# A decoder layer on eight cores: TensorE subtracts three pieces' maxima, the inverse sums come through SBUF, and the second spread stands ahead of the last values

## The chip, the cores and the metric

One Trainium2 chip; the program runs on all 8 of its cores, each with 4 of the 32 sequences. The metric is the time of one execution on the device in microseconds (us), taken at the slowest core; it is the median of several runs. TensorE, VectorE, ScalarE, GpSimd and SyncE each run their own instruction queue in order and meet through semaphores.

## The reference

One layer in three steps with residuals, `x = x + f(layernorm(x))` each time:

```python
x = x + attn(layernorm(x))           # state = retention*state + gamma*outer(v_t, k_t); y_t = (W_static + state) @ q_t
x = x + xattn(layernorm(x), ctx)     # 16 heads of 8: softmax(rope(q) @ rope(k).T / sqrt(8), causal, mask) @ v @ Wo + bo
x = x + ffn(layernorm(x))            # (shared expert + top 2 of 8 routed experts, each silu(x@W1) * (x@W3) @ W2) / 3
```

x is 32 sequences of 64 tokens of 128 features in float32; the experts are 128 to 256 to 128.

## The kernel before, in words

A core holds 256 tokens, as NT = 2 tiles of 128 (`tile(0)`, `tile(1)`, two sequences each). All work is written out once per engine, so the order of the source lines is the order of each engine's queue. There are three stages.

**The first attention, as scans.** `hebbian(n)` (L893) multiplies replicated v by k in PSUM, `scan(n)` (L901) runs the recurrence over a piece of it, both on VectorE. GpSimd multiplies the states by q (`prod`, L386, five instructions after `POOL_READS`), VectorE does the last quarter (`read`, L907), and TensorE projects each product (`project`, L602) as it comes.

**Cross attention.** The scores of a tile lie in four PSUM banks, 16 heads of 64 columns. `PIECES` cuts them into five: pieces 0 and 1 are the halves of tile 0 (128x512), piece 2 the first half of tile 1, pieces 3 and 4 its quarters (128x256). Per piece: `row_max` (L950) and `shift` (L955, scores less their maxima, into `probs`) on VectorE, `exp_piece` (L497) on ScalarE with `q_scale`, `turn_probs` (L689) on TensorE, `turn_piece` (L502, ScalarE) copies the transposed piece to SBUF, `values` (L700) on TensorE. The query's layer norm is folded into `q_scale`, computed by GpSimd from the variances (`mean_var`, L839; L396 to L401). For the row sums, GpSimd adds halves of pieces 0 to 2 twice (`fold_2`, `fold_4`, L408 and L410, three `FOLDED` pieces), VectorE ends them (`sum_up`, L962, and L965 for pieces 3 and 4), inverts (L973) and widens a tile's 16 inverse sums to 128 columns (`widen`, L977). TensorE turns that (`spread_inv`, L708) into `inv_bank`, ScalarE copies the values to SBUF (`raw_values`, L506, `y_raw`) and `divide` (L982) multiplies the two. Then `cross_out` (L721), and the statistics and the normalisation for the last stage (L986 to L990).

**The experts.** Products in a split form: `x_hi`, `w_in_hi` are rounded copies, `x_lo`, `w_in_lo` what is left. ScalarE makes `w_in_hi` (`high_weights`, L477, nine weights e = 0 to 8), GpSimd `w_in_lo` (`low_weights`, L380, e = 0 to 5), VectorE the last three. These conversions are put between the attention's instructions as filler: `HIGH_EARLY`, `HIGH_MIDDLE`, `HIGH_LATE` and `LOW_EARLY` to `LOW_POOL` say which go where. After the last `turn_norm` (L558), ScalarE makes `x_hi` (L527) and VectorE `x_lo` (L995), TensorE computes the gates (L757, L758) and then the experts (`first_hidden`, `hidden` L761, `down` L822) to the end. `keep_busy` (L546) issues products of zeros on TensorE.

Of the kernel before, what the change touches and what calls it, by code (L numbers as in the profile page):

```python
# [7 lines left out]
ALU = mybir.AluOpType  # L8
# [25 lines left out]
FOLDED = 3  # L34
EPS = 1e-5
# [14 lines left out]
BUSY = dict(between_scores=3, before_turns=1, between_cross=1, at_stats=4,  # L50
# [4 lines left out]
LOW_EARLY, LOW_MIDDLE, LOW_FOLDED, LOW_POOL = 1, 2, 4, 6  # L55
# [18 lines left out]
def build(nc, a, out):  # L74
    ctx = ExitStack()
    with ctx:
# [18 lines left out]
        ident = ident_sb[:, :]  # L95
        row_of = sb("row_of", [128, 2, HEADS])
# [62 lines left out]
        eps_hd = sb("eps_hd", [128, NT])  # L159
# [8 lines left out]
        y_raw = sb("y_raw", [128, TOK])  # L168
# [104 lines left out]
        scale_step = sem("scale_step")  # L273
        shifted = sem("shifted")
        probs_done = sem("probs_done")
        probs_turned = sem("probs_turned")
        probsT_done = sem("probsT_done")
        av_mm = sem("av_mm")
        fold_done = sem("fold_done")
        row_sum_done = sem("row_sum_done")  # L280
        y_raw_done = sem("y_raw_done")
# [14 lines left out]
        gate_step = sem("gate_step")  # L296
        h1_mm = sem("h1_mm")
# [52 lines left out]
        def _(pool):  # L350
# [46 lines left out]
            pool.wait_ge(poison_ready, 1)  # L397
            pool.wait_ge(scale_step, 1)
            pool.tensor_tensor(var_eps[1][:, :], eps_hd[:, :], poison[:, :], ALU.add).then_inc(scale_step, 1)
            pool.wait_ge(scale_step, 2)  # L400
            pool.tensor_tensor(q_scale[:, :], var_eps[1][:, :], neg_half[:, :].broadcast_to([128, NT]), ALU.pow).then_inc(rstd_done[1], 1)  # L401
# [3 lines left out]
            for n in range(FOLDED):  # L405
# [4 lines left out]
                pool.tensor_tensor(fold_4[:, n], fold_2[:, n, :, :, 0:SEQ // 4], fold_2[:, n, :, :, SEQ // 4:SEQ // 2], ALU.add).then_inc(fold_done, 1)  # L410
            low_weights(range(LOW_MIDDLE, LOW_FOLDED))
# [3 lines left out]
            low_weights(range(LOW_FOLDED, LOW_POOL))  # L415

            pool.wait_ge(neg_logit_done, 1)
            pool.tensor_tensor(gate_e.ap(), euler[:, :].unsqueeze(2).broadcast_to([128, NT, EXPERTS]), neg_logit.ap(), ALU.pow).then_inc(gate_exp, 1)

        @block.scalar  # L420
        def _(act):
# [70 lines left out]
            def exp_piece(n):  # L492
                j, g0, g1 = PIECES[n]
                if n == 0:
                    act.wait_ge(rstd_done[1], 1)
# [43 lines left out]
        def _(pe):  # L539
# [129 lines left out]
            def score(j):  # L669
# [4 lines left out]
                for pair in ((0, 1), (2, 3)):  # L674
                    for b in range(PER_TILE):
                        at = PER_TILE * j + b
                        for g in pair:
# [3 lines left out]
                            if b == PER_TILE - 1:  # L681
                                m.then_inc(score_mm, 1)
# [489 lines left out]
```

## Time and profile before

| | |
|---|---|
| median of 3 runs (lowest, highest) | 60.73 us (60.62, 61.12) |
| the profiled execution, its own time | 60.74 us |
| its span on the slowest core (core 1; the others 57.9 to 58.7) | 58.8 us |
| busy: TensorE, VectorE, ScalarE, GpSimd | 88%, 71%, 49%, 44% of the span |

The span runs from the first to the last instruction of a core; the rest of the time, 1.94 us, lies around it. A start time in a row counts from the start of core 1's span. Where a row says x2, its duration is from the start of the first to the end of the second, and neighbours on an engine may overlap by some hundredths or a tenth.

### The profile page before, as it was taken

How to read it: one execution, taken by the hardware profiler on the slowest of the kernel's cores; microseconds unless marked ns; L12 is line 12 of the kernel's file. 1: busy time of each engine (PE TensorE's matmuls, PEld its weight loads, DVE VectorE, ACT ScalarE, POOL GpSimd, SP SyncE). 2: the span in 40 equal slices, each digit the busy share in tenths (PEclk: the TensorE clock that was granted, in tenths of full speed). 3: DMA queues.
4: the chain of work that ended last, by engine and by line, in shares of the span. 5: the costliest groups of instructions: out<-in, count | busy, mean ns of one | idle time of the engine just before them, and what ended most of it. 6: DMA issues, size and time to landing. Idle time of an engine off the chain costs nothing.

```text
span 58.8 us, 1257 instructions; the slowest of 8 cores (57.9 to 58.8 us)
## 1 busy us (share of the span) xinstructions
PE 51.5 (88%) x446; PEld 41.3 (70%) x446; DVE 42.0 (71%) x117; ACT 28.6 (49%) x69; POOL 25.9 (44%) x41
## 2 busy tenths in 40 slices
PE   4997699899797989569899689999999999999930
PEld 1331587689686824258586159999999999999920
DVE  0816569999990699999986752499997966844850
ACT  0461343499995972799869864404214124043000
POOL 5605393067988019989970997970000000000000
PEclk9999999999999999999999999999999999999999
DMA  0777899999999810000000000000000000000002
GB/s 0 141 120 205 119 290 341 295 316 306 318 297 370 363 74 0 6 0 0 11 0 0 0 0 0 0 0 0 0 0 11 0 0 0 0 0 0 0 21 68
DMA packets 1896, 5.39 MB, mean 92 GB/s; under 512 B 355, under 2 KB 1123, under 8 KB 1763
## 3 DMA queue, kind: packets, MB, share of 16 engines
q1 hardware_dynamic: 1597, 5.05, 28.6%
q10 hardware_dynamic: 294, 0.28, 2.3%
q8 instruction: 3, 0.05, 0.4%
q14 instruction: 2, 0.02, 0.1%
HBM read 5.20 MB, written 0.13 MB: 91 GB/s over the span
## 4 chain that ended last, share of the span: by engine, by line
PE 50%; DVE 30%; DMA 6%; issue 4%; POOL 4%; ACT 1%; POOLq 0%
PE banks L761 23%; PE banks L822 14%; DMA x<-in_x 6%; PE banks L602 5%; DVE probs L955 5%; DVE smax L950 4%; DVE banks L893 4%; DVE state L901 2%; POOL prod L386 2%; DVE inv_wide L977 2%; POOL rstd L366 2%; DVE stats L835 2%; PE banks L563 1%; PE banks L700 1%; DVE mean_var L839 1%
## 5 line engine op out<-in xcount | busy, mean ns | idle before, releaser
L536 ACT ACTIVATE silu<-banks 128x512 f32<-128x512 f32 x9 | 5.4, 598 | 14.0 <-PE banks L761 14.0
L761 PE MATMUL banks<-x_hi,w_in_hi 128*128 128x256 f32 x36 | 10.9, 303 | 0.0
L761 PE MATMUL banks<-x_hi,w_in_lo 128*128 128x256 f32 x36 | 10.1, 281 | 0.0
L761 PE MATMUL banks<-x_lo,w_in_hi 128*128 128x256 f32 x36 | 10.0, 282 | 0.0
L1036 DVE TENSOR_TENSOR hid<-banks,silu 128x512 f32<-128x512 f32 (+1 forms) x10 | 6.3, 635 | 5.0 <-ACT silu L536 3.7
L822 PE MATMUL banks<-w,hid 128*128 128x128 f32 x72 | 9.4, 275 | 0.0
L822 PEld LDWEIGHTS banks<-w,hid 128*128 128x128 f32 x72 | 8.8, 191 | 0.0
L380 POOL TENSOR_TENSOR w_in_lo<-w_in,w_in_hi 128x512 fp32r<-128x512 f32 x6 | 7.5, 1271 | 0.3 <-ACT w_in_hi L477 0.3
L546 PE MATMUL banks<-const-float32-0.0,zero 128*128 128x512 bf16 x21 | 7.2, 474 | 0.3 <-DVE stats L835 0.3
L761 PEld LDWEIGHTS banks<-x_hi,w_in_hi 128*128 128x128 f32 x36 | 6.8, 189 | 0.1
L761 PEld LDWEIGHTS banks<-x_hi,w_in_lo 128*128 128x128 f32 x36 | 6.8, 189 | 0.0
L761 PEld LDWEIGHTS banks<-x_lo,w_in_hi 128*128 128x128 f32 x36 | 6.7, 188 | 0.0
L386 POOL TENSOR_TENSOR prod<-state,qT 128x256 f32<-128x256 f32 (+1 forms) x5 | 4.6, 945 | 3.3 <-DVE state L901 3.3
L546 PEld LDWEIGHTS banks<-const-float32-0.0,zero 128*128 128x128 bf16 x21 | 2.3, 118 | 4.3 <-issue 2.2
L477 ACT ACTIVATE w_in_hi<-w_in 128x512 fp32r<-128x512 f32 x9 | 5.1, 621 | 0.0
L1051 DVE SCALAR_TENSOR_TENSOR x<-banks,weight,x 128x128 f32<-128x128 f32 x16 | 4.9, 343 | 0.2
L602 PE MATMUL banks<-prod,w_gamma 128*128 128x128 f32 x32 | 4.2, 281 | 0.3 <-POOL prod L386 0.3
L901 DVE TENSOR_TENSOR_SCAN state<-decay,banks 128x256 f32<-128x256 f32 (+1 forms) x6 | 4.4, 760 | 0.0
L602 PEld LDWEIGHTS banks<-prod,w_gamma 128*128 128x128 f32 x32 | 3.8, 191 | 0.8 <-issue 0.7
L366 POOL TENSOR_TENSOR rstd<-var_eps,neg_half 128x1 f32<-128x1 f32 x4 | 2.2, 557 | 4.5 <-DVE var_eps L843 4.4
L497 ACT ACTIVATE probs<-probs,q_scale 128x512 f32<-128x512 f32 (+1 forms) x5 | 3.2, 633 | 2.0 <-POOL q_scale L401 1.5
L689 PE MATMUL banks<-ident,probs 128*128 128x128 f32 x16 | 2.7, 290 | 1.2 <-ACT probs L497 1.2
(133 smaller groups left out, 94.7 us busy)
## 6 DMA issues: line engine op xcount, KB each, us to landing
w_in<-in_w_in SPq DMA_DIRECT2D x3, 768.0 KB, 9.8
w<-in_w SPq DMA_DIRECT2D x1, 1152.0 KB, 15.2
outp<-in_outp SPq DMA_DIRECT2D x1, 704.0 KB, 6.9
kv<-in_kv SPq DMA_DIRECT2D x1, 256.0 KB, 4.8
cross<-in_cross SPq DMA_DIRECT2D x1, 224.0 KB, 7.1
wqkv<-in_wqkv ACTq DMA_DIRECT2D x1, 192.0 KB, 5.0
x<-in_x SPq DMA_DIRECT2D x1, 128.0 KB, 3.3
out<-x SPq DMA_DIRECT2D x2, 64.0 KB, 1.6
```

The costliest lines, as they stand in the source:

```text
L366: pool.tensor_tensor(rstd[s][:, t:t + 1], var_eps[s][:, t:t + 1], neg_half[:, :], ALU.pow).then_inc(rstd_done[s], 1)
L380: pool.tensor_tensor(w_in_lo[:, e], w_in[:, e], w_in_hi[:, e].bitcast(F32), ALU.subtract).then_inc(w_lo_ready, 1)
L386: pool.tensor_tensor(prod[:, r, i0:i1], state[:, r, i0:i1], qT[:, :].unsqueeze(1).broadcast_to([128, i1 - i0, TOK]), ALU.mult).then_inc(po ...
L477: act.activation(w_in_hi[:, e], w_in[:, e], ACT.Copy).then_inc(w_hi_ready, 1)
L536: act.activation(silu[:, e % 2], h1_bank[e % 2].rearrange("q (f n) -> q f n", f=FCH), ACT.Silu).then_inc(silu_done, 1)
L546: mm(dst, zero_bf, zeros, start=True, stop=True, skip_group_check=True)
L602: m = mm(attn_bank[t], w_gamma[:, 2 * r + i, :], prod[:, r, i, tile(t)], start=False, stop=last, skip_group_check=True)
L761: return mm(dst[:, TOK * f:TOK * f + TOK], w[:, e, which, 128 * f:128 * f + 128], x_part[:, :], start=start, stop=stop, skip_group_check=True)
L822: m = mm(down_bank[e % 2][t], hid[:, e % 2, f, tile(t)], w2[:, e, f, :], start=(f == 0), stop=(f == FCH - 1), skip_group_check=True)
L901: dve.tensor_tensor_scan(out, decay[:, 2 * r + i0:2 * r + i1].rearrange("q i b n -> q (i b n)"), rows_of(r, i0, i1), 0.0, ALU.mult, ALU.ad ...
L1036: dve.tensor_tensor(hid[:, e % 2, f], h3_bank[e % 2].rearrange("q (f n) -> q f n", f=FCH)[:, f], silu[:, e % 2, f], ALU.mult).then_inc(hid ...
L1051: dve.scalar_tensor_tensor(x[2][:, t, :], down_bank[e % 2][t], share, x[2][:, t, :], ALU.mult, ALU.add).then_inc(added, 1)
```

## The change

TensorE subtracts the maxima of pieces 0, 3 and 4: a product of `neg_ident` (minus the identity, made once by VectorE at the start) with the maxima, repeated 64 times each, is accumulated on the scores (`shift` on TensorE, line 699 of the new file), and `exp_piece` reads these three from PSUM. VectorE keeps `shift` for pieces 1 and 2, and takes over `turn_piece(1)` from ScalarE. ScalarE no longer copies the values: it copies `inv_bank` to SBUF (`copy_inverse`, `inv_of_value`), and `divide` takes the values from PSUM. TensorE's second `spread_inv` and `cross_residual(1)` stand ahead of `values(4)`. `q_scale` is made per tile, with VectorE scaling the variance (`scale_var`) and GpSimd only taking the power. Two conversions of ScalarE (e = 5, 6) go behind both copies of the inverse; GpSimd's go as 1 (after the folds, and not before the first `widen` is done), 2 and 1 (after the routing weights) where there were 2 and 2. `scan(1)` is put ahead of `hebbian(2)`, and so on. Four products of zeros go.

```diff
+PE_SHIFTS = (0, 3, 4)
+DVE_COPIES = (1,)
-LOW_EARLY, LOW_MIDDLE, LOW_FOLDED, LOW_POOL = 1, 2, 4, 6
+LOW_EARLY, LOW_MIDDLE, LOW_FOLDED, LOW_NORM, LOW_POOL = 1, 2, 3, 5, 6
...
-            pool.wait_ge(q_rot, NT)
-            pool.wait_ge(aggr_done[1], NT)
-            pool.tensor_scalar(eps_hd[:, :], mean_var[1][:, :, 1], EPS, float(HD), ALU.add, ALU.mult).then_inc(scale_step, 1)
...
+            for t in range(NT):
+                pool.wait_ge(var_done[1], t + 1)
+                pool.tensor_tensor(q_scale[:, t:t + 1], var_eps[1][:, t:t + 1], neg_half[:, :], ALU.pow).then_inc(rstd_done[1], 1)
             low_weights(range(LOW_EARLY, LOW_MIDDLE))
...
+            pool.wait_ge(inv_widened, 1)
             low_weights(range(LOW_MIDDLE, LOW_FOLDED))
...
+            pool.wait_ge(weight_ready, 1)
+            low_weights(range(LOW_NORM, LOW_POOL))
...
+            def copy_inverse(j):
+                act.wait_ge(inv_spread, j + 1)
+                act.activation(inv_of_value[:, tile(j)], inv_bank[j], ACT.Copy).then_inc(inv_copied, 1)
...
-            raw_values(0)
+            copy_inverse(0)
+            copy_inverse(1)
             high_weights(range(HIGH_MIDDLE, HIGH_LATE))
-            raw_values(1)
...
+            def shift(n):
+                j, g0, g1 = PIECES[n]
+                pe.wait_ge(neg_ident_ready, 1)
+                pe.wait_ge(max_done, n + 1)
+                for g in range(g0, g1):
+                    m = mm(bank[GROUPS * j + g][:, 0:PER_GROUP * SEQ], neg_ident[:, :], smax[:, j, g].unsqueeze(2).broadcast_to([128, PER_GROUP, SEQ]),
+                           start=False, stop=True, skip_group_check=True)
+                m.then_inc(pe_shifted, 1)
...
-            score(1)
-            pe.wait_ge(shifted, 1)
-            keep_busy(BUSY["before_turns"], bank[1])
+            score(1, ((0, 1), (2, 3)))
+            shift(0)
             turn_probs(0)
             turn_probs(1)
+            shift(3)
+            shift(4)
             pe.wait_ge(biased_done, NT)
             cross_residual(0)
...
             values(3)
+            spread_inv(1)
+            cross_residual(1)
             values(4)
-            cross_residual(1)
-            spread_inv(1)
             cross_out(0)
...
-            for n in range(NP):
-                row_max(n)
-                shift(n)
+            row_max(0)
+            norm_var(1, 1)
+            row_max(1)
+            scale_var(1)
+            shift(1)
+            row_max(2)
+            shift(2)
+            row_max(3)
+            row_max(4)
```

ScalarE from the last copies of the transposed probabilities to `x_hi`, before (`w_in_hi` is the conversion of a weight, L523 loads the table of the next function):

```order
L502 ACTIVATE probsT<-banks 128x256 [waits probs_turned] x2
L506 ACTIVATE y_raw<-banks 128x128 [waits av_mm]
L477 ACTIVATE w_in_hi<-w_in 128x512 [waits loaded_w_in1]
L477 ACTIVATE w_in_hi<-w_in 128x512 [waits loaded_w_in2]
L506 ACTIVATE y_raw<-banks 128x128 [waits av_mm]
L523 ACT_TABLE_LOAD
L523 ACTIVATE table_ready<-neg_half 128x1
L477 ACTIVATE w_in_hi<-w_in 128x512 [waits loaded_w_in2] x2
L527 ACTIVATE x_hi<-banks 128x128 [waits xn_turned2] x2
```

and after:

```order
L513 ACTIVATE probsT<-banks 128x256 [waits probs_turned] x2
L517 ACTIVATE inv_of_value<-banks 128x128 [waits inv_spread] x2
L484 ACTIVATE w_in_hi<-w_in 128x512 [waits loaded_w_in1]
L484 ACTIVATE w_in_hi<-w_in 128x512 [waits loaded_w_in2]
L533 ACT_TABLE_LOAD
L533 ACTIVATE table_ready<-neg_half 128x1
L484 ACTIVATE w_in_hi<-w_in 128x512 [waits loaded_w_in2] x2
L537 ACTIVATE x_hi<-banks 128x128 [waits xn_turned2] x2
```

Two conversions moved from between the two copies to between the second copy and the table load.

GpSimd from the scale of the logits to the folds' end, before:

```order
L396 TENSOR_SCALAR eps_hd<-mean_var 128x2 [waits aggr_done1,q_rot]
L399 TENSOR_TENSOR var_eps<-eps_hd,poison 128x2 [waits scale_step,poison_ready]
L401 TENSOR_TENSOR q_scale<-var_eps,neg_half 128x2 [waits scale_step]
L380 TENSOR_TENSOR w_in_lo<-w_in,w_in_hi 128x512 [waits w_hi_ready]
L408 TENSOR_TENSOR fold<-probs 128x256 [waits probs_done]
...
L410 TENSOR_TENSOR fold<-fold 128x128 [waits fold_done]
L380 TENSOR_TENSOR w_in_lo<-w_in,w_in_hi 128x512 [waits w_hi_ready] x2
```

and after:

```order
L405 TENSOR_TENSOR q_scale<-var_eps,neg_half 128x1 [waits var_done1] x2
L389 TENSOR_TENSOR w_in_lo<-w_in,w_in_hi 128x512 [waits w_hi_ready]
L412 TENSOR_TENSOR fold<-probs 128x256 [waits probs_done]
...
L414 TENSOR_TENSOR fold<-fold 128x128 [waits fold_done]
L389 TENSOR_TENSOR w_in_lo<-w_in,w_in_hi 128x512 [waits w_hi_ready,inv_widened]
```

The two powers, each with a wait of its own on VectorE, stand ahead of the conversion and the folds; after the folds one conversion is left, which waits for the first widened inverse.

TensorE at the end of the cross attention, before (`inv_wide` is the spread, `x_biased` the residual, `vblk` the values):

```order
L708 MATMUL banks<-ident,inv_wide 128x128 [waits probsT_done,inv_widened]
L700 MATMUL banks<-probsT,vblk 32x64 [waits probsT_done]
L700 MATMUL banks<-probsT,vblk 32x64 x3
L700 MATMUL banks<-probsT,vblk 32x64 [waits probsT_done]
L700 MATMUL banks<-probsT,vblk 32x64 x3
L717 MATMUL banks<-ident,x_biased 128x128 [waits probsT_done,shifted]
L708 MATMUL banks<-ident,inv_wide 128x128 [waits probsT_done,inv_widened]
L721 MATMUL banks<-cross,yT 128x128 [waits y_done]
```

and after:

```order
L734 MATMUL banks<-ident,inv_wide 128x128 [waits probsT_done,inv_widened]
L726 MATMUL banks<-probsT,vblk 32x64 [waits probsT_done]
L726 MATMUL banks<-probsT,vblk 32x64 x3
L734 MATMUL banks<-ident,inv_wide 128x128 [waits probsT_done,inv_widened]
L743 MATMUL banks<-ident,x_biased 128x128 [waits probsT_by_dve,probs_done]
L726 MATMUL banks<-probsT,vblk 32x64 [waits probsT_done]
L726 MATMUL banks<-probsT,vblk 32x64 x3
L747 MATMUL banks<-cross,yT 128x128 [waits y_done]
```

The last four values moved behind the second spread and the second residual.

## Rows read from the trace of the kernel before

**Rows 1.** The page: span, and the clock granted to TensorE in 40 slices (tenths)
```profile
span 58.8 us, 1257 instructions; the slowest of 8 cores (57.9 to 58.8 us)
...
PEclk9999999999999999999999999999999999999999
```

**Rows 2.** The chain that ended last, in order of time (start, us, what)
```profile
31.32 0.29 DVE yT L982
...
33.81 0.29 ACT x_hi L527
...
34.87 0.95 PE banks L761 x6
```

**Rows 3.** The timeline (start, us), VectorE, the scans
```profile
12.03 0.67 DVE L893 TENSOR_TENSOR banks<-banks,kT 128x512 f32<-128x512 f32 x1
12.61 1.21 DVE L901 TENSOR_TENSOR_SCAN state<-decay,banks 128x512 f32<-128x512 f32 x1
...
16.07 0.67 DVE L901 TENSOR_TENSOR_SCAN banks<-decay,banks 128x256 f32<-128x256 f32 x1
```

**Rows 4.** The timeline, GpSimd: last product, conversions, folds, one power
```profile
16.50 0.73 POOL L386 TENSOR_TENSOR prod<-state,qT 128x256 f32<-128x256 f32 x1
...
23.03 1.27 POOL L380 TENSOR_TENSOR w_in_lo<-w_in,w_in_hi 128x512 fp32r<-128x512 f32 x1
24.25 0.73 POOL L408 TENSOR_TENSOR fold<-probs 128x256 f32<-128x256 f32 x1
...
27.51 0.46 POOL L410 TENSOR_TENSOR fold<-fold 128x128 f32<-128x128 f32 x1
27.93 2.50 POOL L380 TENSOR_TENSOR w_in_lo<-w_in,w_in_hi 128x512 fp32r<-128x512 f32 x2
29.15 1.27 POOL L380 TENSOR_TENSOR w_in_lo<-w_in,w_in_hi 128x512 fp32r<-128x512 f32 x1
...
32.32 0.56 POOL L366 TENSOR_TENSOR rstd<-var_eps,neg_half 128x1 f32<-128x1 f32 x1 [1.90 <-DVE var_eps L843]
```

**Rows 5.** The timeline, VectorE: variances and maxima
```profile
21.28 0.30 DVE L839 BATCH_NORM_AGGREGATE mean_var<-stats 128x2 f32<-128x6 f32 x2
21.50 0.66 DVE L950 TENSOR_REDUCE smax<-banks 128x8 f32<-128x512 f32 x1
22.19 0.69 DVE L955 TENSOR_TENSOR probs<-banks,smax 128x512 f32<-128x512 f32 x1
...
32.09 0.15 DVE L843 TENSOR_SCALAR var_eps<-mean_var 128x1 f32<-128x1 f32 x1
```

**Rows 6.** The timeline, VectorE: row sums, inverses, widening, division
```profile
27.98 1.30 DVE L977 COPY inv_wide<-inv_sum 128x128 f32<-128x128 f32 x1
29.20 0.40 DVE L965 TENSOR_REDUCE row_sum<-probs 128x4 f32<-128x256 f32 x1
29.53 0.27 DVE L962 TENSOR_REDUCE row_sum<-fold 128x8 f32<-128x128 f32 x1
29.83 0.25 DVE L973 RECIPROCAL inv_sum<-row_sum 128x16 f32<-128x16 f32 x1
30.12 0.39 DVE L977 COPY inv_wide<-inv_sum 128x128 f32<-128x128 f32 x1
```

**Rows 7.** The timeline, TensorE
```profile
13.33 0.60 PE L632 MATMUL banks<-cross,center 128*128 128x256 f32 x2
...
26.34 0.66 PE L689 MATMUL banks<-ident,probs 128*128 128x128 f32 x4 [0.45 <-ACT probs L497]
...
29.33 0.49 PE L708 MATMUL banks<-ident,inv_wide 128*128 128x128 f32 x2 [0.22 <-DVE inv_wide L977]
```

**Rows 8.** The timeline, ScalarE, from the last values' copy to `x_hi`
```profile
30.68 0.28 ACT L506 ACTIVATE y_raw<-banks 128x128 f32<-128x128 f32 x1 [0.51 <-PE banks L700]
30.97 1.28 ACT L523 ACT_TABLE_LOAD   x1
...
32.38 1.13 ACT L477 ACTIVATE w_in_hi<-w_in 128x512 fp32r<-128x512 f32 x2
```

More of the change, by code:

```diff
@@ L34 @@
 FOLDED = 3
+PE_SHIFTS = (0, 3, 4)
+DVE_SHIFTS = tuple(n for n in range(NP) if n not in PE_SHIFTS)
+DVE_COPIES = (1,)
+ACT_COPIES = tuple(n for n in range(NP) if n not in DVE_COPIES)
 EPS = 1e-5
@@ L95, in build @@
         ident = ident_sb[:, :]
+        neg_ident = sb("neg_ident", [128, 128])
         row_of = sb("row_of", [128, 2, HEADS])
@@ L667, in _, with score @@
                 score_bias_under(g)
-            def score(j):
+            def score(j, pairs):
                 if j == 0:
@@ L672, in score @@
                 pe.wait_ge(q_rot, j + 1)
-                for pair in ((0, 1), (2, 3)):
+                for pair in pairs:
                     for b in range(PER_TILE):
@@ L912, in _ @@
             scan(0)
+            scan(1)
             hebbian(2)
-            scan(1)
+            scan(2)
             hebbian(3)
-            scan(2)
+            scan(3)
+            scan(4)
             hebbian(4)
-            for n in range(3, len(SCANS)):
-                scan(n)
+            scan(5)
+            scan(6)
             for t in range(NT):
@@ L934, in _ @@
             dve.tensor_scalar(poison[:, :], masked_most[:, :], OVERFLOW, 0.0, ALU.mult, ALU.mult).then_inc(poison_ready, 1)
+            dve.wait_ge(poison_ready, 1)
+            dve.tensor_scalar(poison_eps[:, :], poison[:, :], EPS * HD, None, ALU.add).then_inc(poison_eps_ready, 1)
             for t in range(NT):
@@ L942, in _, with scale_var @@
                 norm_stats(1, t)
-            for t in range(NT):
-                norm_var(1, t)
+            def scale_var(t):
+                dve.wait_ge(aggr_done[1], t + 1)
+                if t == 0:
+                    dve.wait_ge(poison_eps_ready, 1)
+                dve.tensor_scalar(var_eps[1][:, t:t + 1], mean_var[1][:, t, 1:2], float(HD), poison_eps[:, t:t + 1], ALU.mult, ALU.add).then_inc(var_done[1], 1)
+            norm_var(1, 0)
+            scale_var(0)
             def row_max(n):
@@ L979, in divide @@
             def divide(j):
-                dve.wait_ge(inv_spread, j + 1)
-                dve.wait_ge(y_raw_done, j + 1)
-                dve.tensor_tensor(yT[:, tile(j)], inv_bank[j], y_raw[:, tile(j)], ALU.mult).then_inc(y_done, 1)
+                dve.wait_ge(inv_copied, j + 1)
+                dve.wait_ge(av_mm, LAST_PIECE[j] + 1)
+                dve.tensor_tensor(yT[:, tile(j)], y_bank[j], inv_of_value[:, tile(j)], ALU.mult).then_inc(y_done, 1)
             def normal_stats(t):
```

74 lines of the change are left out of this document (43 added, 31 removed).

## The prediction

> **What bounds the kernel now.** I read the page first: one core spans 58.8 us, the profiled execution took 60.74, so 1.94 lies around the span, and TensorE's granted clock stands at nine tenths or more in all 40 slices [rows 1]. Then the chain that ended last. From 34.87 on it is TensorE's expert products without a gap, to the end [rows 2]; the change touches none of them, so whatever it does must show in the start of the first expert product. That product waits for `x_hi` (33.81 the first), this for the normalisation, this for `divide` of tile 1 at 31.32 [rows 2], and this for the second widened inverse, whose copy started at 30.12 and took 0.39 [rows 6]. Upstream stands the dearest single item: the first widening took 1.30 us for 128x128, beside a conversion of GpSimd that ran from 27.93 [rows 4, 6]. So three things decide: when VectorE gets the row sums (from GpSimd's folds), whether the widening copies are held up, and how long ScalarE needs after the last copy of the cross attention. I follow those by a timetable in the times of core 1 before, and add the shift of the first stage at the end.
>
> **Scans.** Before, VectorE put another instruction between a `hebbian` and the scan that needs it, so the pair overlapped: the scan at 12.61 starts 0.09 before the 0.67 of the `hebbian` at 12.03 is over [rows 3]. Now three scans follow their own `hebbian` directly; each loses that 0.09 and some 0.02 of semaphore, 0.33 together. The first products of GpSimd come earlier by 0.5, but the last one needs the sixth scan, which ended at 16.15 (0.08 into the seventh at 16.07) and now ends at 16.48; the product starts at 16.57, where it started at 16.50 [rows 3, 4]. TensorE's last projections wait for it: **+0.07**. `read` is 0.33 later, at 17.10, and ready before those projections. `neg_ident` and `poison_eps` are one small VectorE instruction each (0.15 by the nearest row [rows 5], 0.2 at 128 columns) in stretches where VectorE waits for others: nothing.
>
> **When the folds start.** VectorE scales the variance of tile 1 only behind the maxima of pieces 0 and 1. First aggregate at 21.28, ending 21.45; scaling to 21.62 (0.15); maximum of piece 0 from 21.57, 0.66 [rows 5]; second aggregate from 22.14; maximum of piece 1 from 22.26 to 22.94; scaling 22.85 to 23.00. GpSimd needs 0.08 to start, 0.56 for the power [rows 4]: 23.64, then the conversion of 1.27, and the first fold starts at 24.84 where it started at 24.25 [rows 4]. The three folds take what they took, from 24.25 to 27.97, 3.72: they now end at 28.56. Everything else that the folds need is early: TensorE's subtraction of piece 0 starts after `score(1)`, whose four waits for zeros are gone, at 22.42. It is two products of 128x256 in float32; the nearest row is the pair of passes of one such product, 0.60 with 0.22 between the starts [rows 7], so 0.87 to 1.03: done by 23.45, exponentials from PSUM done by 24.1 to 24.2, 0.65 ahead of the first fold. So the cost or gain of that subtraction is hidden by GpSimd, up to 0.65. If that cover were gone, VectorE's chain would wait for ScalarE again, as before.
>
> **The row sums and the widenings.** `sum_up(1)` follows the fourth fold instruction by 0.02, and with the spacings of before the first widening starts 3.29 after the first fold, at 28.13, when the last fold instruction starts too (3.26 after the first fold, 28.10). By the rows, a copy of VectorE that meets a GpSimd instruction ends 0.08 after it: 27.98 + 1.30 = 29.28 against the conversion's end at 29.20, and 30.12 + 0.39 = 30.51 against 29.15 + 1.27 = 30.42 [rows 4, 6]. So the first widening ends at 28.56 + 0.08 = 28.64, not 29.28: the change saves 0.64 here. The GpSimd conversion that waited for it runs from 28.72 to 29.99. VectorE goes on with the spacings of [rows 6]: sums at 28.56 and 28.89, reciprocal 29.19, second widening from 29.48, and it meets that conversion: it ends at 29.99 + 0.08 = **30.07**, where it ended at 30.51.
>
> The one reading on which this hangs is the 0.39 of the second widening, which could also be the copy's own length. Then it would end at 29.48 + 0.39 = 29.87. The Trainium skill (SBUF — State Buffer, "Who interferes with whom") says that a `copy` from SBUF to SBUF can take the port pair that VectorE shares with GpSimd, and that whoever comes second blocks for the whole instruction. By that rule, the trace agrees in the first widening (1.30), and the sum keeps 30.07; without it the result would be 0.2 lower.
>
> **TensorE's order.** Its subtractions of pieces 3 and 4 wait for the maxima (25.29 and 25.61 by the timetable) and take 0.44 each at the same spacing; with the residual's 0.22 the transposition of piece 2 starts at 26.44, 0.10 later than before [rows 7]. Pieces 3 and 4 are transposed back to back, since their exponentials are done by 26.8; from there `spread_inv(0)` starts at 28.90 and `values(3)` is over so that the second spread could start at 29.88. It waits for the inverse instead: 30.07 + 0.05, and 0.49 for the pair [rows 7]: 30.61. ScalarE's second copy starts at **30.65**. It started at 30.68 [rows 8]: the earlier inverse has gone into taking the copy off the values and onto the spread, so ScalarE gains nothing. `values(4)` and the second residual now come behind the spread, half a microsecond of products on the path to `divide` of tile 1: 30.12 + 0.45 + 0.2 for the change of shape + 0.64 = 31.40, `divide` at 31.42 against 31.32, and `cross_out(0)`, queued behind `values(4)`, moves the statistics by 0.30. By VectorE alone `x_hi` would thus be 0.30 late.
>
> **ScalarE's tail.** From the second copy to `x_hi` ScalarE has work without a pause. Before: copy at 30.68, table load from 30.97 to 32.25, two conversions from 32.38, free again at 33.41 (32.38 + 1.13, less 0.10 of overlap): 2.73 us, and `x_hi` came at 33.81 because its input came then [rows 2, 8]. Now two more conversions stand between copy and table: 1.13 or 1.15, less 0.10, so 1.04 more and 3.77 in all. `x_hi` starts at 30.65 + 3.77 = 34.42, **0.61 late**. TensorE's gates follow as before, 0.66 behind `x_hi`, but the second `x_hi` no longer has to be waited for, which gives back 0.15: the first expert product at 35.33, against 34.87 [rows 2]: **+0.46**. Before, the two conversions stood in a pause of ScalarE, and cost nothing.
>
> **Later.** GpSimd's last conversion now waits for the routing weights; in the trace before they are ready two experts ahead of its use, and 1.27 fits. The experts' order is the same.
>
> **Sum.** 60.74 + 0.07 + 0.46 = 61.27, and the profiled execution is the median (60.73) but for 0.01: **61.3 us**. A difference within 1% (60.1 to 61.3) is about what a measurement of this kernel can't tell from none; my value lies just at its edge.
>
> **Bounds of the unknown.** The second widening unhindered takes 0.28 (a multiplication of that size) and ends at 29.75; then TensorE's 29.88 rules, the copy starts at 30.41 and the sum is 61.0. If at 28.10 VectorE is first and not GpSimd, the folds end 0.3 later and the second widening 0.08: 61.35. ScalarE's exponential from PSUM and VectorE's copy from PSUM have no row of their kind; between 0.5 and 0.8 (all 128x512 rows) both are hidden by 0.65 and by a second. Small waits, five on the path, may be 0.03 off each: 61.1 to 61.45 round the forecast.
>
> **Rivals.**
> (A) *The stall's whole length comes back, and it is faster.* The first widening lost about 0.9 (1.30 against 0.39), and VectorE loses three subtractions of 0.69 and less [rows 5, 6]. If all that followed moved up by this, the time is 60.74 - 0.9 + 0.07 = 59.9. It needs ScalarE's second copy at 33.81 - 3.77 = 30.04 or earlier, so the second inverse before 29.46; by the timetable the reciprocal is not even done. For it speaks only that the chain of waits runs through the stall. 0.10.
> (B) *The second widening is not hindered.* 61.0, worked out above; for it, that 0.39 might be the copy's own length. 0.14.
> (C) *TensorE's subtractions run slow.* The moving operand repeats a maximum 64 times. No float32 row has such an operand. At twice the price, pieces 3 and 4 take 0.87 more together, the transposition of piece 2 comes that much later, and the second spread is ready at 30.75 and not 30.12: 61.9. It decides from 0.24 more, the slack between 29.88 and 30.12. 0.08.
> (D) *The clock falls.* Four products of zeros go; before, the granted clock never left the upper level, 2.4 GHz [rows 1]. Fallen to 1.2 GHz before the experts, TensorE's pieces of the cross attention double; I take 1.5 to 3 us from the 3.5 us that it is busy from 26.3 to 31: 62.5 or more. Against it: float32 products take the zeros' place. The Trainium skill (TensorE: Matmul & The Clock Gate) says that the gate follows how busy TensorE has been; it is hardly less busy here. 0.04.
> The forecast has what is left, 0.64.
>
> **How the numbers follow.** The forecast's own range is 61.1 to 61.5, B adds 61.0, and A and D are left out with half of C; allowing the timetable 0.25 more on either side the range is 60.8 to 61.8. Above 61.34 (slower by over 1%) lie C, D and some four tenths of the forecast: 0.38. Faster by over 1% is A: 0.10. The rest, 0.52.
>
> **What would show it.** In the changed profile: ScalarE waits for nothing between its second `inv_of_value` and `x_hi`, and `x_hi` is what ended VectorE's wait for `x_lo`; the first fold half a microsecond later than before against the start of the statistics; both widenings ending 0.08 behind a GpSimd instruction, the first in 0.5 us, the second in 0.6; a first expert product 0.5 later. It is wrong if `x_hi` waits for TensorE still, if the folds start with the first exponential, or if TensorE's subtractions are longer than 0.44 a bank.

## The result, and the profile after

The changed kernel takes **61.75 us** (median of four executions, 61.29 to 62.92), beside 60.92 for the kernel before on the same chip (four, 60.62 to 61.29): ratio **1.0118 [1.0061, 1.0175]**, so slower by about 1.2%. Forecast were 61.3 and a range of 60.8 to 61.8; the profiled execution took 61.29. Executions in which a whole die ran at a lower clock, or that took over 1.5% more than the kernel's fastest (here the one of 62.92), are left out of every ratio here.

Two lines of the page of the changed kernel answer to [rows 1]: the span, and TensorE's granted clock.

```profile
span 59.3 us, 1273 instructions; the slowest of 8 cores (58.7 to 59.3 us)
...
PEclk9999999999999999999999999999999999999999
```

The chain that ended last, in order of time (start, us, what), answers to [rows 2]:

```profile
22.42 1.12 PE banks L699 x4
...
24.36 1.26 PE banks L708 x8
25.62 0.94 PE banks L699 x4
...
31.44 0.43 PE banks L747 x2
...
31.90 0.31 DVE stats L1031
...
32.68 0.56 POOL rstd L375
33.27 0.42 DVE xn L1035
...
34.78 0.29 ACT x_hi L537
35.06 0.04 issue
35.10 0.28 PE banks L785
```

The two profiled cores reached the statistics of tile 0 of x1 at nearly the same time (20.88 before, 20.85 after), so their rows can be held side by side to within 0.03. The timeline of GpSimd (start, us), to [rows 4]:

```profile
23.65 1.27 POOL L389 TENSOR_TENSOR w_in_lo<-w_in,w_in_hi 128x512 fp32r<-128x512 f32 x1
24.88 0.73 POOL L412 TENSOR_TENSOR fold<-probs 128x256 f32<-128x256 f32 x1
...
28.14 0.46 POOL L414 TENSOR_TENSOR fold<-fold 128x128 f32<-128x128 f32 x1
28.76 1.27 POOL L389 TENSOR_TENSOR w_in_lo<-w_in,w_in_hi 128x512 fp32r<-128x512 f32 x1 [0.16 <-DVE inv_wide L1022]
```

VectorE, to [rows 5, 6]:

```profile
28.17 0.51 DVE L1022 COPY inv_wide<-inv_sum 128x128 f32<-128x128 f32 x1
...
29.52 0.59 DVE L1022 COPY inv_wide<-inv_sum 128x128 f32<-128x128 f32 x1
...
31.55 0.29 DVE L1027 TENSOR_TENSOR yT<-banks,inv_of_value 128x128 f32<-128x128 f32 x1 [1.24 <-PE banks L726]
```

TensorE, to [rows 7]:

```profile
25.46 1.10 PE L699 MATMUL banks<-smax,neg_ident 128*128 128x256 f32 x4
...
26.62 0.60 PE L708 MATMUL banks<-ident,probs 128*128 128x128 f32 x4
...
29.56 0.63 PE L726 MATMUL banks<-probsT,vblk 128*32 128x64 f32 x8
30.17 0.49 PE L734 MATMUL banks<-ident,inv_wide 128*128 128x128 f32 x2
30.49 0.39 PE L743 MATMUL banks<-ident,x_biased 128*128 128x128 f32 x2
30.81 0.63 PE L726 MATMUL banks<-probsT,vblk 128*32 128x64 f32 x8
...
35.34 0.37 PE L789 MATMUL banks<-x_hi,w_in_hi 128*128 128x256 f32 x1
```

ScalarE, to [rows 8]:

```profile
30.69 0.28 ACT L517 ACTIVATE inv_of_value<-banks 128x128 f32<-128x128 f32 x1 [0.75 <-PE banks L734]
30.86 1.14 ACT L484 ACTIVATE w_in_hi<-w_in 128x512 fp32r<-128x512 f32 x2
32.02 1.28 ACT L533 ACT_TABLE_LOAD   x1
...
34.46 0.59 ACT L537 ACTIVATE x_hi<-banks 128x128 fp32r<-128x128 f32 x2
```

The reader is to see four things. The folds start 0.6 later than before (24.88, were 24.25). The first widening, 1.30 before, takes 0.51. The second still stretches until GpSimd's conversion is over (28.76 + 1.27 = 30.03; it ends at 30.11). And ScalarE has no pause from its second copy at 30.69 to `x_hi` at 34.46, and the first expert product comes at 35.34, where it came at 34.87. The chain that ended last runs through the second `x_hi` (34.78), and before it through TensorE's transposition of that input (34.44 + 0.31 = 34.75). ScalarE was free at 34.74, so the two were level.

One core's row is not the slowest core's time, as cores start up to 1 us apart. So everything below is measured on all eight cores of a profiled execution, in three stretches: *first stage*, from the first statistics of x to those of x1 (the shortest of the eight counts; it is longer on single cores, by up to 0.4 before and 0.7 after the change, where TensorE's zero products at the start still run when the first normalised rows are ready); *interval*, from there to the first expert product (median; the eight agree within 0.03 where the clock is full); *experts*, from there to the end.

| kernel | first stage | interval | experts | ratio to before |
|---|---|---|---|---|
| before | 16.76 | 14.00 | 23.84 | 1 |
| changed | 16.90 | 14.49 | 23.86 | 1.0118 [1.0061, 1.0175] |
| e1 conversions between the copies | 16.89 | 14.34 | 23.84 | 1.0066 [1.0036, 1.0096] |
| e2 values first | 16.89 | 14.92 | 25.35 | median 64.03 us, before 60.98 |
| e3 both paths relieved | 16.89 | 13.91 | 23.84 | 1.0002 [0.998, 1.0024] |
| e4 wait for both widenings | 16.89 | 14.44 | 23.85 | 1.0133 [1.0033, 1.0233] |
| e5 old scan order | 16.75 | 14.49 | 23.85 | 1.0084 [1.0039, 1.0129] |
| e6 one subtraction on TensorE | 16.89 | 14.49 | 23.85 | 1.0077 [1.0033, 1.0122] |
| e7 e6 and e4 | 16.89 | 14.25 | 23.84 | 1.0040 [0.9996, 1.0083] |
| e8 together | 16.76 | 13.66 | 23.89 | 0.9904 [0.9868, 0.9940] |
| e11 both spreads first | 16.75 | 13.56 | 25.79 (clock 0.81) | 0.9927 [0.9900, 0.9954] |

The three differences of the changed kernel, 0.14 + 0.49 + 0.02 = 0.65, are 1.07% of 60.74; the other rows agree with their ratios within the intervals, but for e8, whose ratio is better than its 0.29 us make (0.9952). Part of that lies outside the stretches: the time around the slowest core's span is 1.70 to 1.79 us in every execution of e8, and 1.90 to 2.05 in the kernel before on the same chip. The executions of e6, e7 and e11 have some 1.7 too; what sets this time was not followed.

### The profile page after: what moved, and what is told of

Its sections match the earlier page's. It is cut to its first block, busy times and chain, and to the rows that moved or that the text cites. A ratio compares the mean times of both kernels' runs of the same rounds, so it can differ in the third digit from the quotient of the medians.

```text
span 59.3 us, 1273 instructions; the slowest of 8 cores (58.7 to 59.3 us)
## 1 busy us (share of the span) xinstructions
PE 53.1 (90%) x450; PEld 43.2 (73%) x450; DVE 42.4 (72%) x119; ACT 27.9 (47%) x68; POOL 26.1 (44%) x40
## 4 chain that ended last, share of the span: by engine, by line
PE 73%; DVE 12%; issue 6%; ACT 2%; POOL 2%; DVEq 0%; ACTq 0%
PE banks L789 22%; PE banks L850 14%; PE banks L556 8%; DVE banks L922 4%; PE banks L726 4%; PE banks L708 4%; DVE state L930 4%; PE banks L699 3%; PE banks L689 2%; PE banks L670 2%; PE banks L568 2%; PE banks L646 2%; PE banks L573 2%; PE banks L612 2%; PE banks L734 1%
## 5 line engine op out<-in xcount | busy, mean ns | idle before, releaser
L546 ACT ACTIVATE silu<-banks 128x512 f32<-128x512 f32 x9 | 5.4, 598 | 14.1 <-PE banks L789 14.1
L556 PE MATMUL banks<-const-float32-0.0,zero 128*128 128x512 bf16 x17 | 6.7, 543 | 0.0
L423 POOL TENSOR_TENSOR gate_e<-euler,neg_logit 128x16 f32<-128x16 f32 x1 | 2.9, 2907 | 0.6 <-DVE neg_logit L1108 0.6
```

Source lines behind the costliest of these rows:

```text
L546: act.activation(silu[:, e % 2], h1_bank[e % 2].rearrange("q (f n) -> q f n", f=FCH), ACT.Silu).then_inc(silu_done, 1)
L556: mm(dst, zero_bf, zeros, start=True, stop=True, skip_group_check=True)
```

## The experiments

**e1: is ScalarE's tail all of it?** The conversions go back between the two copies.

```diff
             copy_inverse(0)
-            copy_inverse(1)
             high_weights(range(HIGH_MIDDLE, HIGH_LATE))
+            copy_inverse(1)
```

> The changed kernel with one edit: ScalarE makes the two conversions of experts 5 and 6 between its two copies of inverse sums, as it did in the kernel before between its two copies of values, and not behind the second one. Measured on every core: the interval from the statistics of tile 0 of x1 to the first expert product, 14.00 us before and 14.49 after the change, and the total. Theory T (two paths that nearly tie: ScalarE's tail and the TensorE/VectorE path from the fourth and fifth values to the statistics): ScalarE's copy of x_hi for tile 0 comes about 0.4 us earlier, but the one of tile 1 stays (34.78 us on the core profiled), so the first expert product comes at 35.19 and not 35.34: interval 14.34, the total 0.15 us less than the changed kernel's. Rival (ScalarE's tail alone is the cause): interval back at 14.00 to 14.05, total 0.45 less.

Measured: interval 14.34, as theory T had it to the hundredth; the rival's 14.00 is out. ScalarE's timeline shows why:

```profile
30.87 0.27 ACT L517 ACTIVATE inv_of_value<-banks 128x128 f32<-128x128 f32 x1
31.16 1.28 ACT L533 ACT_TABLE_LOAD   x1
...
34.16 0.28 ACT L537 ACTIVATE x_hi<-banks 128x128 fp32r<-128x128 f32 x1 [0.47 <-PE banks L568]
34.77 0.28 ACT L537 ACTIVATE x_hi<-banks 128x128 fp32r<-128x128 f32 x1 [0.34 <-PE banks L568]
```

ScalarE now waits for TensorE ahead of both `x_hi`, and the second one comes as late as ever. Of the 0.49 only 0.15 belongs to the tail alone; for the rest a second path, through TensorE and VectorE, is just as late.

**e2: the old order of the last values.**

```diff
-            spread_inv(1)
+            values(4)
             cross_residual(1)
-            values(4)
+            spread_inv(1)
```

> The changed kernel with one edit: TensorE's old order at the end of attention, the last values, the second residual and only then the second spread of inverse sums. Theory T: the spread starts about 0.5 us later (30.70 in place of 30.17), ScalarE's second copy 31.22 in place of 30.69, and as conversions and table load stand behind that copy, x_hi and the first expert product move with it: interval 15.0 (from 14.49), total 0.5 us more than the changed kernel's. Rival (the VectorE path alone sets the end, through the division at 31.55 us that needs the last values): the division stays at 31.5, interval 14.5, total unchanged.

Measured: interval 14.92 (15.0 expected): the copy behind the spread leads, as T says, and the rival falls. But the experts took 25.35 in place of 23.86, which neither had. TensorE's timeline up to them, and the windows 36 to 40 us (length, busy time and count of PE, PEld, DVE, ACT, POOL, then the granted clock, DMA share, GB/s):

```profile
34.23 0.30 PE L568 MATMUL banks<-ident,xn 128*128 128x128 f32 x1 [0.16 <-DVE xn L1035]
35.53 0.28 PE L785 MATMUL banks<-wg_parts,x_hi 128*128 128x16 f32 x1 [1.00 <-DVE x_lo L1040]
```

```profile
36.00:38.00 2.00, 2.00 (x11) 2.00 (x11) 0.34 (x2) 0.60 (x1) 0.15 (x2) 0.50 0.00 0
38.00:39.00 1.00, 1.00 (x7) 1.00 (x7) 0.00 (x0) 0.00 (x0) 1.00 (x1) 0.50 0.00 0
39.00:40.00 1.00, 1.00 (x9) 1.00 (x9) 0.69 (x1) 0.05 (x1) 1.00 (x1) 0.81 0.00 0
```

TensorE stood still from 34.53 to 35.53, waiting for ScalarE's late `x_hi`. The expert products after that ran at 0.50, which is 1.2 GHz, from about 36.0 to 39.4 on this core, and through a like stretch, begun between 35.7 and 37.2, on each of the other seven; the 1.5 us come from there. The wait was 0.36 in the changed kernel.

**e3: both paths relieved.** One conversion goes into each of two idle stretches of ScalarE, ahead of its copy of turned piece 3 and ahead of its first copy of inverse sums; on TensorE the last values come first, and the residual last.

```diff
             turn_piece(2)
+            high_weights(range(HIGH_MIDDLE, HIGH_MIDDLE + 1))
             turn_piece(3)
             turn_piece(4)
+            high_weights(range(HIGH_MIDDLE + 1, HIGH_LATE))
             copy_inverse(0)
             copy_inverse(1)
-            high_weights(range(HIGH_MIDDLE, HIGH_LATE))
...
+            values(4)
             spread_inv(1)
             cross_residual(1)
-            values(4)
```

> The changed kernel with both paths relieved. ScalarE makes the conversion of expert 5 in its idle time ahead of its copy of turned piece 3, and that of expert 6 ahead of the first copy of inverse sums; TensorE computes the last values ahead of the second spread, and the second residual behind it. Theory T: second spread 30.4, second copy 30.9, division of tile 1 at 31.2 to 31.3 (from 31.55), statistics 31.57 (from 31.90), ScalarE's tail about 0.8 us shorter than the path beside it: first expert product 34.86, interval 14.0 as before the change, total 0.45 to 0.5 us less than the changed kernel's. Rival (GpSimd's late folds and the late second widening hold everything, so that order on TensorE and ScalarE matters only for what it delays): interval 14.3 as with the conversions alone.

Measured: interval 13.91 (14.0 expected), ratio 1.0002 [0.998, 1.0024]. TensorE and VectorE in its timelines:

```profile
30.38 0.49 PE L735 MATMUL banks<-ident,inv_wide 128*128 128x128 f32 x2
...
34.77 0.35 PE L790 MATMUL banks<-x_hi,w_in_hi 128*128 128x256 f32 x1
```

```profile
31.21 0.29 DVE L1028 TENSOR_TENSOR yT<-banks,inv_of_value 128x128 f32<-128x128 f32 x1 [0.88 <-ACT inv_of_value L517]
```

Two queue orders, and nothing else, give back the whole loss of the interval and 0.09 more. TensorE's order alone, in e2, had made it 0.43 longer: it pays only when no long tail stands behind ScalarE's second copy. That the second spread is 0.21 later than in the changed kernel (30.17) costs nothing once no conversion stands behind it and no values stand ahead of the division.

**e4: what is the second widening worth?**

```diff
-            pool.wait_ge(inv_widened, 1)
+            pool.wait_ge(inv_widened, 2)
             low_weights(range(LOW_MIDDLE, LOW_FOLDED))
```

> The changed kernel with one edit: GpSimd waits for both widenings of inverse sums (not the first alone) ahead of the conversion of 1.27 us, so that nothing of GpSimd runs beside the second widening, which took 0.59 us beside it. Theory T: the widening takes 0.28 to 0.39 us by itself, the second spread starts as soon as TensorE is through with the fourth values, 29.97 in place of 30.17, and both paths move by that: interval 14.29 to 14.35, total 0.15 to 0.2 less. GpSimd's later conversion is hidden, as GpSimd waits 2.65 us for the variances behind it. Rival (0.59 us, like the 0.39 of the kernel before, is the widening's own length, or 0.51 like the first one): spread unchanged, interval 14.42 to 14.5.

VectorE and TensorE in its timelines:

```profile
29.59 0.23 DVE L1022 COPY inv_wide<-inv_sum 128x128 f32<-128x128 f32 x1
```

```profile
29.62 0.63 PE L726 MATMUL banks<-probsT,vblk 128*32 128x64 f32 x8
30.18 0.49 PE L734 MATMUL banks<-ident,inv_wide 128*128 128x128 f32 x2
```

The widening takes 0.23 by itself: neither 0.59, nor the 0.39 of before, is its own length. Yet the interval fell by only 0.05, to 14.44, a third of what I expected: the spread follows the start of the fourth values by 0.56, as it does wherever a spread follows values of one head group, so that in the changed kernel TensorE itself was ready at 30.12 (29.56 + 0.56), only 0.05 before the spread started.

**e5: the scan order.** `hebbian` and `scan` in the old order, nothing else.

```diff
-            scan(1)
             hebbian(2)
-            scan(2)
+            scan(1)
             hebbian(3)
-            scan(3)
-            scan(4)
+            scan(2)
             hebbian(4)
-            scan(5)
-            scan(6)
+            for n in range(3, len(SCANS)):
+                scan(n)
```

> The changed kernel with the old order of the hebbian products and scans on VectorE, and nothing else undone. Theory T: the stretch from the first statistics of x to those of x1, whose shortest value over the cores was 16.76 us before and 16.90 after the change, goes back to 16.76, and the rest stays (interval to the first expert product 14.49), so the total falls by 0.13 us. Rival (0.13 is TensorE's or GpSimd's doing and not the order's): the stretch stays at 16.90.

Measured: shortest first stage 16.75, interval 14.49, ratio 1.0084. So the new order costs 0.14, by itself. GpSimd's last products, in the changed kernel's core 0 and in this one's core 3:

```profile
15.90 0.73 POOL L395 TENSOR_TENSOR prod<-state,qT 128x256 f32<-128x256 f32 x1 [0.48 <-DVE state L930]
```

```profile
15.52 1.41 POOL L395 TENSOR_TENSOR prod<-state,qT 128x256 f32<-128x256 f32 x2
```

The first is from the changed kernel: the last product waits 0.48 for the sixth scan. In the second, with the old order, two products run back to back.

**e6: TensorE's subtractions.** VectorE subtracts the maxima of pieces 3 and 4 again.

```diff
-PE_SHIFTS = (0, 3, 4)
+PE_SHIFTS = (0,)
...
-            shift(3)
-            shift(4)
             pe.wait_ge(biased_done, NT)
...
             row_max(3)
+            shift(3)
             row_max(4)
+            shift(4)
```

> The changed kernel, but TensorE subtracts the maxima of piece 0 alone; VectorE subtracts those of pieces 3 and 4 behind their maxima, as before the change. TensorE has 0.94 us less to do ahead of the values. Theory T (TensorE and the second widening are level at the second spread, within 0.06 us): TensorE comes free earlier and waits for the widening, which still ends at 30.11 us; the second spread stays at 30.17 and the interval at 14.44 to 14.49. Rival (the subtractions on TensorE are the cause, as the chain that ended last ran through TensorE without a pause from 22.42 us on): the interval falls by 0.4 or more, to 14.1 or below. That VectorE's copy of turned piece 1 comes 0.75 later would delay the values of piece 1 to 27.15 at most, which costs nothing by itself.

Measured: 14.49. Though the chain that ended last ran through TensorE without a pause from 24.36 to 31.87, 0.94 us less work on it was worth nothing. TensorE's row says what took over:

```profile
29.58 0.49 PE L734 MATMUL banks<-ident,inv_wide 128*128 128x128 f32 x2 [0.19 <-DVE inv_wide L1022]
```

**e7: e6 and e4 together.**

> As the kernel with one subtraction on TensorE, and GpSimd waits for both widenings ahead of its conversion, which alone gave 0.05 us (interval 14.44) though the widening fell from 0.59 to 0.23 us. Theory T: now neither is late, the second spread comes at 29.81 in place of 30.17, and the residual, the last values, the division and ScalarE's tail with it: interval 14.10 to 14.2, far more than the two edits apart (0.05 and 0.0). Rival (something third sets the end, such as TensorE's fourth values or VectorE): 14.4 or more.

Measured: interval 14.25 (14.1 to 14.2 expected). Alone the edits gave 0.00 and 0.05, together 0.24: two constraints that were level, TensorE and the widening. The spread, however, came 0.56 behind the fourth values again (28.86, 29.43 on core 1), and not behind the widening, which ended at 29.25; that is the rest of the 0.36 I had counted. Of the 0.94 us of products taken from TensorE, only 0.19 reached the spread, since TensorE now waits 0.46 for ScalarE's exponentials ahead of transposing piece 2.

**e8: together.** e6, e4, ScalarE's conversions one ahead of each copy of inverse sums, `values(4)` ahead of `spread_inv(1)`, `turn_probs(3)` and `(4)` ahead of `values(1)`, the old scan order, and GpSimd:

```diff
-LOW_EARLY, LOW_MIDDLE, LOW_FOLDED, LOW_NORM, LOW_POOL = 1, 2, 3, 5, 6
+LOW_EARLY, LOW_MIDDLE, LOW_FOLDED, LOW_NORM, LOW_POOL = 1, 1, 2, 5, 6
```

> Meant to beat both kernels: on top of the changed kernel, one subtraction on TensorE, GpSimd waits for both widenings, its conversion of expert 1 stands behind them in place of ahead of the folds and that of expert 2 behind the reciprocal roots, TensorE turns pieces 3 and 4 ahead of the values of piece 1 and computes the last values ahead of the second spread, ScalarE converts one expert ahead of each copy of inverse sums, and the old scan order. Theory T, worked out from rows: folds start 0.5 us earlier (24.4), the last ends at 28.05; VectorE's row sums bound the second widening to 29.75; spread 29.8, copy 30.35, division 30.65; interval 13.3 to 13.45 (14.00 before, 14.49 after), the stretch before it 16.77, total 0.6 to 0.7 us below the kernel before, ratio 0.989 to 0.990. Rival (freed time turns into idle time of TensorE that the clock gate answers, as with the values first, where the expert products ran 1.5 us longer): slower than the kernel before.

Measured: 60.56 us median beside 61.24, ratio 0.9904 [0.9868, 0.994], faster than the kernel before, and by the ratios than the changed one. The interval is 13.66, not 13.3 to 13.45. VectorE and TensorE:

```profile
29.16 0.23 DVE L1021 COPY inv_wide<-inv_sum 128x128 f32<-128x128 f32 x1
```

```profile
29.39 0.89 PE L727 MATMUL banks<-probsT,vblk 128*32 128x64 f32 x16
30.21 0.49 PE L735 MATMUL banks<-ident,inv_wide 128*128 128x128 f32 x2
```

The inverse was there at 29.39, earlier than the 29.75 that I had worked out, but the spread was queued behind sixteen products of values that take 0.82.

**e11: both spreads ahead of the last values.**

```diff
             spread_inv(0)
-            values(3)
-            values(4)
-            spread_inv(1)
             cross_residual(1)
+            spread_inv(1)
+            values(3)
+            values(4)
```

> The kernel with everything together (interval 13.66 us, spread 30.21, copy 30.74, division 31.05) with one more move on TensorE: both spreads, with the second residual between them, ahead of the last eight and eight values. Its second widening ended at 29.39, yet the spread waited for values until 30.21. Expected from its rows: spread 29.44, second copy 30.3 (behind a conversion), last values at 30.06 and done at 30.69, division of tile 1 at 30.75 in place of 31.05, so that the interval falls by 0.3 to 13.36 and the total by as much, ratio to the kernel before 0.985. Rival (values in two parts cost TensorE more than in one, or ScalarE's copy behind the conversion binds): 13.5 to 13.66.

Measured: interval 13.56, ratio 0.9927 [0.99, 0.9954] (before on this chip 62.72 us): a third of what I expected. Counted from the statistics of x1, the division of tile 1 did come 0.19 earlier. But `cross_out(0)`, which the next statistics need, now stands behind all the values: it runs from 30.46 to about 30.95 on core 0, and they start at 30.99. The ratios of e8 and e11 are from different chips; only the intervals can be compared, 0.10 apart.

**e9, e10, e12: zero products in TensorE's wait.** Two of them on the changed kernel (e9, and again as e12), four on e2 (e10).

```diff
             turn_norm(2, 1)
+            keep_busy(2, bank[7])
             gates(0)
```

> The changed kernel with two more zero products on TensorE between its transpose of tile 1 of the normalised rows and the gate products, where it waits from 34.74 to 35.10 us in the profiled run. Runs so far show single cores at a mean granted clock of 0.97 and with a span 1 to 2 us longer: 3 of 32 core executions of the changed kernel, 7 of 80 with the old scan order, 11 of 96 with one subtraction, all with ScalarE's long tail, but 0 of 168 with the tail shortened and 0 of 152 of the kernel before run beside them. Theory T (the wait for ScalarE's x_hi leaves TensorE idle long enough for the clock to fall now and then, a second price of the tail): at most 1 of 80 core executions or so at 0.97, medians near the undisturbed 61.3 us, while the interval from x1's statistics to the first expert product stays at 14.49. Rival (the 0.97 has nothing to do with this wait): it comes as often as in the kernels above, in 5 to 10% of core executions.

> The kernel with the values first (second spread, second copy and x_hi 0.45 us later, interval 14.92 us, and then all expert products from 35.8 to about 39.2 us at a granted clock of 0.50, 25.35 us from the first of them to the end where other kernels need 23.86) with four zero products in TensorE's wait ahead of the gate products. Theory T (that wait, 34.53 to 35.53 us, is what the clock gate answers): clock 1.0 on the cores, interval 14.92, end 23.86 behind the first expert product, total 0.43 more than the changed kernel's 61.3. Rival (the order of the values or anything else ahead costs the clock): 1.5 us longer than that, as without the zeros.

> The same kernel as the changed one with two more zero products, run again, since the chip of that call granted every kernel, the one before too, a clock of 0.81 from 43 us on, so that single cores at 0.97 could not be told there. The expectation stands: by theory T the interval to the first expert product is 14.49 us and hardly any core execution (at most 1 in 80) shows 0.97; by the rival 4 to 10 of 80 to 96 do, as in the kernels with ScalarE's long tail.

All three fell where the clock granted was 0.81 from 43 to 45 us on (the kernel before took 62.72 and 62.51 us beside them), and in e9 and e10 on some cores also from about 17 to 24 us. So the totals say little: 65.08, 64.50 and 63.16 us, the first two with ratios of 1.0372 [1.0346, 1.0398] and 1.0356 [1.0313, 1.0399]. In e9, 2.1 to 3.2 us of each execution lie outside the slowest core's span, where the kernel before has 1.9 to 2.0; why was not followed. The stretches still say something. The window 36 to 38 us of e10:

```profile
36.00:38.00 2.00, 2.00 (x20) 2.00 (x19) 1.03 (x3) 0.67 (x2) 1.15 (x1) 1.00 0.00 0
```

At the same interval as e2 (14.92 on six of its cores), with the wait filled, the clock stays at 1.00 from 36 to 38 us on all eight cores, where it was 0.50 to 0.80: that the wait brought it down in e2 is shown. For the changed kernel itself e9 and e12 kept 14.49 on twelve of sixteen cores, as expected. Whether single cores fall less often can't be told in e9. In e12 no core execution of 64 stands below the two levels that the kernel before has beside it too, 0.95 and 0.97. In the runs of the other kernels, but for e11, a mean granted clock of 0.97 over one core's execution marks such a fall (it is that of e2's cores):

| kernels | core executions at 0.97 |
|---|---|
| before | 1 of 408 |
| tail shortened: e1, e3, e8 | 0 of 240 |
| long tail: changed, e4, e5, e6, e7 | 3 of 32, 1 of 32, 7 of 80, 11 of 96, 2 of 80: 24 of 320 |
| e2, wait 1.0 us | 22 of 32 |

In the profiled executions of the five kernels with the long tail TensorE waits 0.36 us ahead of its first gate product, on all but one of the 40 cores for `x_hi`; in the others of the table, but for e2, the profile shows no wait there.

So the long tail seems to have a second price, outside the profiled execution: on about one core in thirteen the clock falls, with a span of 60 to 61 us and not 59. Since the slowest of eight cores counts, it lengthens many executions (62.14 and 62.92 of the four of the changed kernel), and the median with them. That this comes from the wait, and not from something else that the tail brings, is shown for e2 and e10; for the changed kernel it is what the table suggests. e12 supports it, with none in 64 where the table's rate would give about five, but at clock levels of its own.

## Why the prediction was right, and where it was not

**The sum.** The mechanism held: ScalarE has no pause between its second copy and `x_hi`, and the first expert product came 0.47 later (35.34, was 34.87). In all, the stretches grew by 0.65 where 0.53 was forecast (0.14 for 0.07, 0.49 for 0.46, 0.02 for nothing), which makes 61.39. That the profiled execution took 61.29 isn't in the stretches, so its closeness to 61.3 is in part luck. The median of 61.75 lies only 0.05 inside the range, for a reason that the forecast put at nothing: two of the four executions had cores at a mean clock of 0.97; the other two took 61.29 and 61.37.

**Folds.** Forecast 24.84 for the first and 28.10 for the last fold instruction; 24.88 and 28.14. The scaling of the variance, queued behind the maxima, does delay the folds.

**Widenings.** 28.64 and 30.07 forecast; 28.68 and 30.11. The reading on which it hung, that the 0.39 of before was held up too, is right: e4 measures 0.23. The Trainium skill (SBUF — State Buffer, "Who interferes with whom") has the second comer to the shared port pair blocked for the whole instruction; the trace agrees, with 0.59 beside GpSimd's conversion and 0.23 without. Rival B was wrong in its premise, and also in its price: the unhindered widening is worth 0.05 and not 0.3.

**TensorE's order: the step that failed.** I gave TensorE a slack of 0.24 ahead of the second spread (ready 29.88 against 30.12). It had 0.05. The last 0.98, from the first spread to the end of the fourth values, was right; the 0.24 was lost before it, as the first spread came at 29.14 and not at 28.90. Most of that stands ahead of piece 2's transposition (26.62, not 26.44): the two subtractions began at 25.46, behind the transposition of pieces 0 and 1, and took 0.94 for 0.88. So the second spread came about when forecast (30.17 for 30.12) while I had the margin wrong; rival C would have cost from 0.05 more, not from 0.24. Its own mechanism didn't occur, at 0.47 a bank. But that is over the 0.44 which I had named as a sign of being wrong, and by that sign the forecast of TensorE's part was.

**The two paths.** ScalarE's tail was forecast to the hundredth, 3.77 from 30.65 and measured from 30.69 to 34.46. The path through VectorE was a little mis-sized: the statistics late by 0.30 in the forecast, and 0.36 later than before in the trace (31.90, were 31.54). Both paths end within 0.15 of each other at the first expert product, as e1 shows, and the sum, +0.46, is close to the measured +0.49. My own numbers held this near tie (35.33 by the tail; 34.87 + 0.30 = 35.17 by VectorE), and I didn't say so. A reader who had taken the tail to be the cause and undone it would have got back 0.15.

**Scans.** +0.07 forecast, 0.14 measured (e5): on core 0 the last product started 12.52 us into the stretch that begins with the statistics of x (15.90 less 3.38), where it was 12.39 before, 0.06 later than by my timetable. The three scans that follow their own `hebbian` start 0.70 to 0.71 behind its start on that core, where they started 0.58 behind it before: each loses 0.12 to 0.13 and not 0.11, which makes 0.05 of the 0.06.

**Rivals.** A (the stall's length comes back) is out: the first widening took 0.79 less, but it ended only 0.60 earlier (28.68, was 29.28), and the second one, beside GpSimd's conversion, only 0.40 earlier (30.11, was 30.51). D, the clock, had 0.04 and the wrong place. At the four removed zero products nothing happened: the profiled clock stays up throughout. Where it fell, on single cores of other executions, the table points to TensorE's wait for `x_hi`. The Trainium skill (TensorE: Matmul & The Clock Gate, "What's actually happening") has the gate follow how busy TensorE has been lately; the trace agrees, in e2 with 0.50 behind a wait of 1.00 us and in e10 with 1.00 once it was filled.

## What to carry to other kernels

Look for work that stood in a pause of an engine, and follow it when the operation ahead of it moves: two conversions that were free between two copies made ScalarE's tail longer by their whole 1.04 us behind the second. When two paths tie, undoing one alone shows little or does harm (0.15, and 0.43 the wrong way; 0.00 and 0.05), and only both together show the size (0.58; 0.24), so a chain that runs through one engine without a pause doesn't prove that less work there helps. And a short wait may bring TensorE's clock down on some cores without showing it in the profiled execution: count the granted clocks of all executions, not only those of the profiled one.

## What the hardware showed unexpectedly

- VectorE's copy from SBUF to SBUF of 128x128 float32 takes 0.21 to 0.23 us undisturbed (e4, e8), 0.39 to 1.30 when it meets a GpSimd instruction. An instruction on 128x2 is hit alike: on core 0 `poison` took 1.12 in the changed kernel, where it took 0.17 before, ending 0.02 behind GpSimd's conversion.
- Values of one head group (eight products of 128x64) hold a following product of another shape back by 0.56; two such groups in a row take 0.82. The sixteen products of piece 2, which alternate between two head groups, take 0.57 (28.57 to 29.14 in the changed kernel).
- ScalarE's exponential of 128x512 takes 0.69 from PSUM and 0.71 from SBUF.
- In the profiled executions of e9 to e12 the clock fell to 0.81 between 41 and 45 us; in the others it stayed at 1.00 in the same products. e1 to e4, at 1.00, and e9 to e11, at 0.81, are on record with the same chip number, so the number of the chip doesn't decide it. The Trainium skill (TensorE: Matmul & The Clock Gate, "Seeing it yourself") names a current limit of 13/16 when several cores of a die run dense products; the trace agrees in its level for e9 to e12, and not for the others. It lengthens the experts from 23.85 to between 25.0 and 25.9 us.
